# A graph attention network: the rows of one visit in 62 fetched by SP with one-row DMAs instead of GpSimd's gather, and the edge features moved to ScalarE's DMA queue

## The edit

SP takes over the last of each superblock's 62 visits (slot `G - 1`), except in the first two superblocks of layer 0. The source numbers of the 128 edges of a chunk are packed two to a 32-bit word (13 bits each) by VectorE and stored in DRAM as `vsrc`. SP loads the 64 words of a visit into `spix`, eight of them at a time into registers, and issues one DMA of one row of `table` for each number, 128 DMAs per superblock. It may start them when both halves of the ring side are free. GpSimd issues 61 gathers per superblock in place of 62. VectorE waits for both kinds of arrival, on semaphores of their own.

SP's issue of the edge feature loads and of the stores of their products moves to ScalarE. The two halves of `rdall` are counted on one semaphore each, where they shared one.

The buffers and semaphores:

```diff
+    vsrc = nc.dram_tensor("vsrc", (NVB, P // 2), INT32).ap()
...
+            spix = sb("spix", [1, 2, P // 2], INT32)
...
+            rd_spread = [sem("l_rd_spread0"), sem("l_rd_spread1")]
+            rows_fetched = [[sem(f"l_rows_fetched{h}{i}") for i in range(2)] for h in range(2)]
```

On SP:

```diff
+                    fetch = [sp.alloc_register(f"row{k}") for k in range(16)]
+
+                    def load_sources(order, m_sb, h):
+                        sp.wait_ge(s["spix_loaded"], 16 * order + 1)
+                        sp.sem_inc(s["sp_paused"], 1)
+                        sp.dma_start(spix[:, h, :], vsrc[bass.ds(m_sb * G + G - 1, 1), :]).then_inc(s["spix_loaded"], 16)
+
+                    def fetch_rows(g, order, h):
+
+                        sp.wait_ge(s["slots_free"], 2 * g + 2)
+                        sp.sem_inc(s["sp_paused"], 1)
+                        sp.wait_ge(s["spix_loaded"], 16 * order + 17)
+                        sp.sem_inc(s["sp_paused"], 1)
+                        for r0 in range(0, P // 2, 8):
+                            some = fetch[r0 % 16:r0 % 16 + 8]
+                            sp.load(some, spix[0:1, h, r0:r0 + 8])
+                            for k in range(8):
+                                word = sp.snap(some[k], min_val=0, max_val=(1 << 2 * RBITS) - 1)
+                                for i in range(2):
+                                    row = nc.s_assert_within(word >> RBITS if i else word & ((1 << RBITS) - 1), 0, N - 1,
+                                                             skip_runtime_bounds_check_because="a word holds two node numbers")
+                                    p0 = r0 + k + i * P // 2
+                                    sp.dma_start(ring[p0:p0 + 1, h * G + G - 1, 0:ROW], table[bass.ds(row, 1), :])\
+                                        .then_inc(rows_fetched[h][i], 16)
...
+                    def superblock(l, pr, h):
+                        m_sb = 2 * pr + h
+                        order = l * NSB + m_sb
+                        if isinstance(l, int):
+                            store_ti(m_sb, h)
+                        sp.wait_ge(s["struct_used"], l * NSB + m_sb + 1)
+                        load_rows(m_sb + 2, h, not isinstance(l, int))
+                        load_sources(order, m_sb + 2, h)
+                        for q in range(2):
+                            next_rd(l, m_sb + 1, m_sb + 2, q)
+                        fetch_rows(l * NSB + m_sb + 2, order, h)
...
                     with sp.Fori(1, L) as l:
                         store_table(l)
+                        for h in range(2):
+                            load_sources(l * NSB - 2 + h, h, h)
+                        sp.wait_ge(s["table_stored"], 16 * NQ * (l + 1))
+                        fetch_rows(l * NSB, l * NSB - 2, 0)
                         for q in range(2):
                             next_rd(l, 0, 1, q)
+                        fetch_rows(l * NSB + 1, l * NSB - 1, 1)
```

On GpSimd:

```diff
-                    def superblock(l, pr, h, fresh_wait):
+                    def superblock(l, pr, h, fresh_wait, slots=G - 1):
...
-                        for k in range(G):
+                        for k in range(slots):
```

On ScalarE, for each tile of edge features:

```diff
                         keep_turned(c + 1, 1, p)
+                        load_ea(jpar, nxt)
+                        if not rest:
+                            store_t(j - 1, 1 - jpar, before)
                         keep_t(c, jpar, 0, half, p)
```

On VectorE:

```diff
-                        dve.wait_ge(gathered[h], 16 * G * pair)
+                        dve.wait_ge(gathered[h], 16 * ((G - 1) * pair + 1))
+                        for i in range(2):
+                            dve.wait_ge(rows_fetched[h][i], 8 * P * (pair - 1) + 1)
...
+                        link(v.scalar_tensor_tensor(eit[:, b0:b1, P + 2:P + 2 + P // 2], eit[:, b0:b1, P + 2 + P // 2:EIW], RBITS,
+                                                    eit[:, b0:b1, P + 2:P + 2 + P // 2],
+                                                    ALU.logical_shift_left, ALU.bitwise_or))
```

More of the change, by code:

```diff
@@ L26 @@
 TBITS = 6
+RBITS = 13
+assert N <= 1 << RBITS
 assert NT <= 1 << TBITS and TBITS * PACK <= 24
@@ L211, in build @@
             names = ["x_turned", "x_turned_kept", "h_made", "h_kept",
-                     "table_stored", "struct_used", "slots_free", "index_staged", "rd_spread", "hot_t_made",
+                     "table_stored", "struct_used", "slots_free", "index_staged", "hot_t_made",
                      "d_picked", "set_links", "dve_links", "logits_cols", "logits_rows", "prefix_max", "tails_row", "carry_row",
@@ L217, in build @@
                      "var_made", "std_made", "std_turned", "nodes_cleared", "x_beta", "centred", "v_made",
-                     "v_stats", "v_spread", "v_var", "v_std", "v_std_turned", "v_scales", "out_made", "out_stored", "x_again", "base_set",
+                     "v_stats", "v_spread", "v_var", "v_std", "v_std_turned", "v_scales", "out_made", "out_stored", "x_again", "base_set", "spix_loaded",
                      "ea_turned", "ea_kept", "t_made", "t_kept", "t_masked",
                      "chunk_staged", "d_taken", "fcol_made", "outside_made", "act_paused",
-                     "pool_paused", "pe_paused", "dve_paused"]
+                     "pool_paused", "pe_paused", "dve_paused", "sp_paused"]
             s = {n: sem("l_" + n) for n in names}
@@ L324, in load_rd @@
                             sp.wait_ge(s["hot_t_made"], used)
-                            sp.wait_ge(s["rd_spread"], 16 * order)
+                            sp.wait_ge(rd_spread[q], 16 * order + 1)
                         sp.dma_start(rdall[:, q, :],
                                      rdrows[bass.ds(m_sb * G + q * HG, HG), :].rearrange("v e -> (v e)")
-                                     .partition_broadcast(P)).then_inc(s["rd_spread"], 16)
+                                     .partition_broadcast(P)).then_inc(rd_spread[q], 16)
                     def next_rd(l, m_pick, m_load, q):
-                        load_rd(l * RLAYER + (m_pick + 1) * 2 + q, m_load, q, l * DLAYER + m_pick * DSB + (q + 1) * NBT + 1)
+                        load_rd(l * NSB + m_pick + 1, m_load, q, l * DLAYER + m_pick * DSB + (q + 1) * NBT + 1)
                     def store_table(l):
@@ L346, in store_masks @@
                             .then_inc(z["masks_stored"], 16)
+                        sp.dma_start(vsrc[b0 * P:b1 * P, :].rearrange("(b r) e -> r b e", r=P),
+                                     eit[:, b0:b1, P + 2:P + 2 + P // 2]).then_inc(z["masks_stored"], 16)
                     for h in range(2):
                         sp.sem_inc(ti_stored[h], 1)
+                        sp.sem_inc(rd_spread[h], 1)
+                        for i in range(2):
+                            sp.sem_inc(rows_fetched[h][i], 1)
+                    sp.sem_inc(s["spix_loaded"], 1)
                     sp.dma_start(cl, chunk_last.partition_broadcast(P)).then_inc(z["dst_loaded"], 16)
@@ L359, in _ @@
                                  params.partition_broadcast(P)).then_inc(z["weights_loaded"], 16)
-                    load_ea(0, 0, PRE[0][1])
-                    load_ea(1, 1, PRE[1][1])
                     store_table(0)
@@ L367, in _ @@
                     sp.dma_start(ntile[:, :], packed).then_inc(z["row_back"], 16)
[L368 to L389, removed]
@@ new lines, in _ @@
+                    store_masks(0)
+                    store_masks(1)
+                    sp.wait_ge(z["ends_made"], 1)
+                    for f in range(2):
+                        sp.dma_start(perv[f, :].rearrange("(b r) -> b r", r=P), pv2[:, f, :])\
+                            .then_inc(z["ends_stored"], 16)
+                    sp.wait_ge(z["ends_stored"], 32)
+                    sp.wait_ge(z["masks_stored"], 96)
+                    load_rows(0, 0, False)
+                    load_rows(1, 1, False)
@@ L390, in _ @@
+                    load_rd(0, 0, 0, None)
+                    load_rd(0, 0, 1, None)
                     for q in range(2):
                         next_rd(0, 0, 1, q)
-                    with sp.Fori(0, EPAIRS) as pr:
-                        for h in range(2):
[L394 to L415, removed]
+                    def superblock(l, pr, h):
[9 more added lines that the diff above has]
+                        fetch_rows(l * NSB + m_sb + 2, order, h)
@@ L417, in _ @@
+                    with sp.Fori(0, NP2 - 1) as pr:
+                        for h in range(2):
+                            superblock(0, pr, h)
                     for h in range(2):
@@ L429, in _ @@
                         store_table(l)
+                        for h in range(2):
+                            load_sources(l * NSB - 2 + h, h, h)
+                        sp.wait_ge(s["table_stored"], 16 * NQ * (l + 1))
+                        fetch_rows(l * NSB, l * NSB - 2, 0)
                         for q in range(2):
                             next_rd(l, 0, 1, q)
```

(49 more changed lines are left out.)

## The program it belongs to

```python
def layer(h_in, p):
    Wl, asl, adl, Wel, ael, bl, gl, bel = p
    h = h_in @ Wl                                    # 6250 x 128
    a = (h @ asl)[src_f] + (h @ adl)[dst_f] + ea_f @ (Wel @ ael)
    a = jnp.where(a > 0, a, 0.2 * a)
    m = jax.ops.segment_max(a, dst_f, num_segments=n)
    ea = jnp.exp(a - m[dst_f])
    denom = jax.ops.segment_sum(ea, dst_f, num_segments=n)
    alpha = ea / denom[dst_f]
    out = jax.ops.segment_sum(h[src_f] * alpha[:, None], dst_f, num_segments=n) + bl
    ...                                              # layer norm with gl, bel
h, _ = jax.lax.scan(layer, x, ...)                   # 3 layers
x = _layernorm(x + h)
```

## The kernel as it stood

| | before |
|---|---|
| time, median of 3 runs (lowest, highest) | 6557.72 us (6548.35, 6561.16) |
| profiled execution: time, span | 6549.25 us, 6547.5 us |
| GpSimd busy | 4650.5 us (71%) |
| TensorE matmul busy | 4170.0 us (64%) |
| VectorE busy | 3563.3 us (54%) |
| ScalarE busy | 1925.1 us (29%) |
| gathers `ring<-table` | 4836, mean 949 ns |
| TensorE's granted clock, mean | 0.542 of full speed |
| DMA queues, share of 16 engines: GpSimd's, SP's | 21.7%, 13.7% |

### Profiler output for the unedited kernel

One profiled execution on the slowest core, in us unless ns is written; L12 is line 12 of the kernel. 1 busy time (PEld: TensorE's weight loads), 2 busy tenths in 40 slices (PEclk: granted clock), 3 DMA queues, 4 the chain that ended last, 5 costly groups with the idle time before them and its releaser, 6 DMA issues. The chain is left out here.

```text
span 6547.5 us, 140015 instructions
## 1 busy us (share of the span) xinstructions
PE 4170.0 (64%) x20672; PEld 3568.3 (54%) x20673; DVE 3563.3 (54%) x13752; ACT 1925.1 (29%) x6098; POOL 4650.5 (71%) x4897
## 2 busy tenths in 40 slices
PE   7788888878887545555555555644555555655562
PEld 7777777777786334444444444433444444444442
DVE  4455555555556645555555555554555555555557
ACT  2344343334333222222222222222222222322223
POOL 6677777777777277777777777727777777777771
PEclk6666566666655655555555555565555555555555
DMA  7444444444443223333333333322333333333331
GB/s 202 131 136 133 132 136 132 137 139 133 133 132 88 59 74 82 81 81 86 82 81 81 81 86 81 81 58 74 81 81 81 87 81 82 81 81 87 81 81 54
DMA packets 288240, 636.98 MB, mean 97 GB/s; under 512 B 119645, under 2 KB 161137, under 8 KB 287809
## 3 DMA queue, kind: packets, MB, share of 16 engines
q0 software_dynamic: 160368, 326.43, 21.7%
q1 hardware_dynamic: 122685, 301.15, 13.7%
q10 hardware_dynamic: 4756, 5.61, 0.3%
HBM read 609.97 MB, written 22.83 MB: 97 GB/s over the span
## 5 line engine op out<-in xcount | busy, mean ns | idle before, releaser
L477 POOL DMA_INDIRECT ring<-table,ixs x4836 | 4588.0, 949 | 1727.2 <-issue 1693.8
L671 PE MATMUL bank<-ring,hot 128*128 x9672 | 2640.0, 442 | 709.3 <-DVE hot L1146 441.1
L671 PEld LDWEIGHTS bank<-ring,hot 128*128 128x128 f32 x9672 | 2164.4, 314 | 937.9 <-issue 925.8
L1141 DVE TENSOR_TENSOR nodes<-nodes,bank 128x134 f32 x4836 | 1423.1, 294 | 1395.0 <-PE bank L671 986.6
L1146 DVE TENSOR_SCALAR hot<-iota_row,rdcol 128x128 f32<-128x128 f32 x4836 | 1368.1, 302 | 276.3 <-issue 231.0
L857 ACT ACTIVATE ring<-ring,wcol x4836 | 1457.0, 389 | 136.9 <-DVE ring L1115 131.8
L846 ACT ACTIVATE wrow<-diff 62x128 f32<-62x128 f32 x78 | 24.1, 309 | 3369.4 <-DVE diff L1103 3369.4
L616 PE MATMUL bank<-dsplit,hot_t 128*128 x4836 | 684.7, 183 | 335.1 <-issue 92.4
L616 PEld LDWEIGHTS bank<-dsplit,hot_t 128*128 128x128 bf16 x4836 | 533.1, 118 | 609.9 <-issue 532.4
L552 PEld LDWEIGHTS bank<-vcol,eat 128*128 128x128 f32 (+1 forms) x3136 | 594.8, 282 | 1.1 <-issue 0.7
L552 PE MATMUL bank<-vcol,eat 128*128 128x3 f32 (+1 forms) x3136 | 560.2, 301 | 0.4 <-ACT tcol L789 0.3
(11 more groups left out here) (184 smaller groups left out, 1411.0 us busy)
## 6 DMA issues: line engine op xcount, KB each, us to landing
rdall<-rdrows SPq DMA_DIRECT2D x158, 992.0 KB
ea<-in_edge_attr SPq DMA_DIRECT2D x197, 512.0 KB
ring<-table,ixs POOLq DMA_INDIRECT x4836
table<-hbuf SPq DMA_DIRECT2D x36, 260.0 KB, 3.0
strow<-struct SPq DMA_DIRECT2D x80, 77.5 KB
tirow<-tirows SPq DMA_DIRECT2D x54, 93.0 KB
tnat<-tcol SPq DMA_DIRECT2D x195, 12.0 KB
out<-nodes SPq DMA_DIRECT2D x12, 256.0 KB
```

What stands on the lines that cost most here:

```text
L477: p.indirect_dma_start(ring[:, h * G + k, 0:ROW], None, table, bass.IndirectOffsetOnAxis(ixs[:, h, k:k + 1], 0))\
L671: t.matmul(visit_sum(u), hot[:, u % 8, :], ring[:, bass.ds(h * G + q * HG + u, 1), :], start=True, stop=True)\
L1141: v.tensor_tensor(own, own, visit_sum(u), ALU.add)\
```

## Measured

The edit cost 2.8% of the run time.

The changed kernel takes 6735.48 us (6720.62 to 6738.18, four runs); the kernel before, run beside it, takes 6556.23 us. The ratio is 1.0281, with a 95% interval of 1.0269 to 1.0294: slower by 179 us.

A forecast was written before the change was run, and what follows sets the result against it. GpSimd's gathers were taken to bound most of the kernel, VectorE and TensorE most of layer 0. Savings of 65 us in layers 1 and 2 and 5 us in layer 0 made 70 us less; predicted 6495 us, between 6465 and 6620.

The forecast's parts named there:

- What sets the period: Layers 1 and 2: GpSimd's gathers are on the path; one fewer saves 1.25 us in each of 52 superblocks, 65 us.
- the 489 us that VectorE waited for gathers: All of VectorE's wait for gathers lies in layers 1 and 2, about 9.4 us in each of 52 superblocks.
- The terms of the sum: Whole kernel: 65 us gained in layers 1 and 2 plus 5 us in layer 0 make 70 us less.
- What a fetched row costs SP: SP's one-row loads: 0.50 to 0.57 us a row, reading of the words included, 64 to 73 us for a visit.
- the step that failed: SP's other work: some 3 us per superblock, so its cycle closes at 67 to 76 us, just under the new 76.3.
- the second step that failed: Layer 0: the gain is hidden behind 78.5 us paced by VectorE and TensorE, but for 5 us in the last four superblocks.
- ScalarE's queue: ScalarE: its new DMA issues should fit in its idle time.
- The other side: A row costs SP 0.62 us, its 82 us cycle sets every layer's period, about 6850 us; chance of slower 0.35.

## Looking back

### Why the prediction was wrong: SP's cycle was summed up too short, and layer 0 was left out

A period is here the time from the start of one superblock to the start of the next, 25 in a layer; the words are the packed row numbers that SP loads for each visit that it fetches.

**The main cause.** The kernel is slower because SP's serial time per superblock, 80.4 us in layers 1 and 2, exceeds the 77.5 us that GpSimd's gathers had set as the period there, and this costs 102.5 of the 188.8 us between the two profiled executions. The same lateness of SP costs 36 us more in the last three periods of layer 0. Most of the remainder, 53 us in the first 22 periods of layer 0, comes with the fetches as well, by a way that stays open (below).

Two runs show it from both sides. With SP's address work and register loads taken away and all transfers kept (the 128 DMAs take constant rows), the kernel takes 6509.9 us, where the kernel before beside it takes 6547.1. With only the wait of 3.4 us for the words taken away, by asking for them one superblock earlier, it takes 6551.6 us, 1.0014 of the kernel before (1.0002 to 1.0026) in place of 1.0281, with the row DMAs as long as ever (70.58 us from first to last). The first run also rules out, for layers 1 and 2, that the 9,728 small transfers slow the gathers: the gather's mean is 949 ns before and after.

**What sets the period.** The forecast said that GpSimd's 62 gathers of about 1.25 us set the period of a superblock in layers 1 and 2, and that 61 of them would make it 76.3 us and save 65 us. That part was right. With SP's 128 DMAs on fixed addresses, so that SP was not the bound, the period was 76.4 us where it had been 77.5, and the two layers took 60 us less. Two readings on the way were loose. An issue of 0.35 us beside each gather of 949 ns would make 80.5 us for 62; between gathers in steady flow it is 0.30, which gives the 1.25 that the sum used. And the 489 us that VectorE waited for gathers were not 9.4 in each of 52 superblocks: 98 us fell to the starts of layers 1 and 2, 8 to the end of layer 0, and the others mostly alternate between 0.6 and 14. The terms of the sum, 6558 less 70, give 6488 us; the forecast was put at 6495.

**What a fetched row costs SP.** The estimate was 0.50 to 0.57 us a row with the reading of the words, 64 to 73 us for a visit. In layers 1 and 2 of the changed kernel the 128 rows take 65.0 us (0.508 each: about 0.23 for the DMA, the rest for unpacking, address and bookkeeping) and the eight loads of words into registers 6.5 us (0.81 each), 71.5 us together. That is inside the range, at its upper end, in part by luck: the 0.34 us taken for a load itself was half of a stretch of two loads, which holds the gap between them, and a small load alone took 0.24 to 0.26. With fixed addresses a row took 0.30 us.

**What else SP does: the step that failed.** The forecast allowed some 3 us per superblock for all of SP's other work. The trace of the changed kernel has 8.9 us:

| SP's cycle, layers 1 and 2 | us |
|---|---|
| 128 rows: unpack, address, issue | 65.0 |
| 8 register loads of 8 words | 6.5 |
| wait until the 64 words have landed in SBUF | 3.4 |
| the other seven DMAs: waits passed at once, addresses, issue | 4.1 |
| jump back to the loop's head, half of it per superblock | 1.4 |
| sum | 80.4 |

The forecast had the cycle close at 67 to 76 us; it became 80.4, above both GpSimd's 76.3 and the old 77.5, and the measured period is just that. The words' load was part of the change, and SP waits for it in the same superblock in which it issues it: its issue was priced and not its landing, about 5 us after the issue, of which only the two `rdall` issues hid a part. The `rdall` loads had been set aside as waits for VectorE; once SP is late their waits are gone but their issue still counts. Nothing in SP's order of time before showed its jump, as SP was waiting at that moment.

The Trainium skill, DMA: Bandwidth & Descriptors, section "Issuing engines are not separate DMA queues", says that starting DMAs on several engines saves only the sequencer's time to start them, "which is usually small relative to the DMA itself". For rows of 520 bytes the measurement differs: the issue with its addresses and register loads is 71.5 us of an 80.4 us cycle. The section "Rules for kernel authors" of the same page advises to issue a DMA early and to wait on its semaphore late; the run with the words asked for one superblock ahead agrees, with 151 us less in layers 1 and 2.

**Layer 0: the second step that failed.** The forecast took GpSimd to be hidden in layer 0, counted 5 us of gain for its last superblocks, and put the effect of the fetches there at nothing as long as SP kept up. Instead the layer took 90 us more between its first and last superblock's start, about half of the loss. With the fetches left out in layer 0 alone the layer took 1952.9 us (1954.4 before) and the kernel 6639.9 us, so the fetches bring about the loss there as well.

In its last three periods, where a superblock had taken 63 to 70 us, VectorE now waits 43 us for the rows and the stretch takes 36 us more. With fixed addresses it took 191.7 us (195.7 before), so here too the cause is SP's time for words and addresses.

In the first 22 VectorE waits for rows only in three early ones, 9.3 us in all. Their 53 us go with TensorE's granted clock, 0.62 before and 0.60 after; the clock moves between its two levels there (0.5 is 1.2 GHz, 1.0 is 2.4 GHz), and the full level was granted for 420 us of these periods before and for 348 after. Across the six kernels' traces the 22 periods are the shorter, but for a few us, the longer the full level was granted: 1804 us at 341, 1812 at 348, 1759 at 420, 1762 at 451, 1750 at 481 and 1718 at 580. One of these, 1762, fetches in layer 0, and executions of one kernel differ by up to 51 us, so a single trace does not give the size of this part; by the medians the kernels with and without the fetches in layer 0 are about 85 us apart, the last three periods included.

Over the whole span, the mean granted clock averaged 0.5385 to 0.540 over the runs of each of the three kernels that fetch in layer 0 (18 runs, 0.534 to 0.545 singly) and 0.546 to 0.548 over those of the three that don't (33 runs, 0.540 to 0.555 singly), while layers 1 and 2 had 0.50 in the traces. The profiled execution of the kernel before had 0.542, so the two groups overlap in single runs and differ in the mean. It was low also with fixed rows, where SP is not late. So the fetches in layer 0 go with less time at 2.4 GHz, and why they do stays open; no run here separates the transfers from the changed rhythm of the superblocks. It fits with this that the kernel with fixed rows saved only 37 us where layers 1 and 2 alone gave 60. A share of SP is not excluded either: late in layer 0 its fetches start 82.5 us apart, of which it waits only 1.9 for another engine, so its own cycle there is about 80.6 us, and the 22 periods before averaged 79.9.

**ScalarE's queue.** That the edge features' DMAs would fit in ScalarE's idle time was right: with the fetches taken out and this kept, the kernel took 6553.6 us, a ratio of 1.0011 (1.0001 to 1.0021).

**The other side.** The case that was named for a slower kernel, SP's cycle setting the period, is the one that came in layers 1 and 2. It was put at 82 us a cycle by way of a row at 0.62 us and at 6850 us in all; the cycle was 80.4 with a row at 0.56, all reading included, so it was made long more by the rest of the cycle than by the row. The total came out lower since the periods of layers 1 and 2 averaged 79.6 us, the first ones being short, and not 82. That those of layer 0 averaged 81.8 (78.2 before), near the 82 of that case, is in part chance, as SP's lateness is shown only for the end of that layer.

### What to carry to other kernels

When work moves to an engine that only issues, write down that engine's whole cycle as a sum, from its own order of time: each issue with its address work, each register load, the loop's jump, and the landing of every load that it waits for in the cycle that issues it. Waits that end elsewhere before the change shrink to nothing once that engine is late, but its own round trips don't. If the sum is within a few per cent of the period to be beaten, a single round trip decides; ask for it one iteration earlier before judging the idea. And price the moved work in every stage, also in one where the relieved engine is not the bound: about half of this loss came from such a stage.

### What the runs showed of the hardware

- A DMA of one 520-byte row cost SP 0.508 us with its number unpacked from a register and 0.30 us with a constant address; the issue itself was 0.225 us in the former.
- A register load of eight words from SBUF cost SP 0.81 us. SP's jump at the loop's end cost 2.8 us per pair of superblocks in layers 1 and 2, in a loop body of 256 row DMAs and 14 others.
- The load of 256 bytes of words landed 5.4 us after its issue (median in layers 1 and 2), behind 128 row DMAs in the same queue.
- 128 such row DMAs per superblock left GpSimd's gather at a mean of 949 ns, as without them.
